# One opening block for two normalisations of a two-layer graph and attention network

### Which function is being tuned?

```python
edge_index = jnp.stack([src, dst])
xn = _layernorm(x, axis=-1)                                    # no gain, no shift
x = x + _L0_gnn_ref(xn, edge_index, L0_gnn_W, L0_gnn_b) \
      + _L0_mix_ref(xn[None], L0_mix_proj, L0_mix_ln1_g, L0_mix_ln1_b, ...)[0]
...
def _L0_gnn_ref(x, edge_index, W, b):
    ...
    h = x @ W
    msg = h[row] * norm[:, None]
    out = jax.ops.segment_sum(msg, col, num_segments=n) + b
    return out

def _L0_mix_ref(x, proj, ln1_g, ln1_b, ln2_g, ln2_b, W1, b1, W2, b2):
    def _layernorm(x, g, b):
        m = jnp.mean(x, axis=-1, keepdims=True)
        v = jnp.mean(jnp.square(x - m), axis=-1, keepdims=True)
        return (x - m) * jax.lax.rsqrt(v + LN_EPS) * g + b
    ...
    h = _layernorm(x, ln1_g, ln1_b)
    qkv = h.reshape(B, N, H, Dh).transpose(0, 2, 1, 3)
    q_p = _softmax_features(qkv, proj, is_query=True)          # uses 0.5 * sum(xn**2) of each head
    k_p = _softmax_features(qkv, proj, is_query=False)
    ...
    x = x + attn
    h2 = _layernorm(x, ln2_g, ln2_b)
    h2 = jax.nn.gelu(h2 @ W1 + b1, approximate=False) @ W2 + b2
    return x + h2
```

### What was edited?

The two blocks become one (`opening`). The variance of the normalised rows is v/(v+eps), where v is that of x, so both deviations come from one set of statistics (std0, std1, and r01 as one over their product). The rows are normalised once with both and turned once. Each turned tile is evicted twice by ScalarE: as it is, into F, for the weight of the graph network, whose product is scaled by std1 when it is taken; and with gain and shift folded in, chunk by chunk, into FT. VectorE makes the rows with gain and shift in HV, sums the squares that ScalarE makes from HV, and at the end normalises x again with the first deviation alone (`plain_rows`). The edge places are worked out in two halves (`count`, `put`), with their small product after tile 1 instead of tile 3. The scatters are cut in two parts, 40 columns in the block and 120 beside the attention.

```diff
-SCATTERED = (30, 60, EC)
+SCATTERED = (40, EC)
...
+SQUARES = {5: (0, 1), 6: (2, 3), 7: (4, 5), 8: (6, 7), 9: (8, 9)}
+def opening(nc, k, a):
+    stats, aggregated, root0, root1, small, normal, turned, stored = (
+        k.sem(f"ln0_{s}") for s in ("stats", "aggr", "root0", "root1", "small", "normal", "turned", "stored"))
+    weights, made, taken = (k.sem(f"features_{s}") for s in ("weights", "made", "taken"))
+    kept = [k.sem(f"features_kept{i}") for i in range(2)]
+    folds, affine, gained, rows, plain, squared, summed, ones = (
+        k.sem(f"heads_{s}") for s in ("folds", "affine", "gained", "rows", "plain", "squared", "summed", "ones"))
+    loaded, proj_turned, copied = (k.sem(f"proj_{s}") for s in ("loaded", "turned", "copied"))
+    k.edges_placed = k.lasting_sem("edges_placed")
     with ExitStack() as ctx:
-        HS = ctx.enter_context(nc.sbuf_tensor("HS_made", [PT, NT, D], F32))
-        W = ctx.enter_context(nc.sbuf_tensor("gcn_W", [128, KD, D], F32))
-
+        sb = lambda n, sh: ctx.enter_context(nc.sbuf_tensor(f"open_{n}", sh, F32))
+        W, HS, F = sb("W", [128, KD, D]), sb("HS", [PT, 4, D]), sb("F", [128, 2, KD, PT])
+        st, mv, std0, std1, r0, r01 = sb("st", [PT, NT, 2, 6]), sb("mv", [PT, NT, 2]), *(
+            sb(n, [PT, NT]) for n in ("std0", "std1", "r0", "r01"))
+        gc, gb, squares, pdup = sb("gc", [128, 2, KD]), sb("gb", [PT, 2, D]), sb("squares", [PT, 2, D]), sb("pdup", [128, 2, 2, DH0])
         edges = EdgePlaces(nc, k, a, ctx)
-        product = row_steps(k, W, (loaded, 16), made, stored)
-
-        def load(sp):
-            sp.dma_start(W[:], chunks_of(a["L0_gnn_W"])).then_inc(loaded, 16)
-            edges.load(sp)
-
-        def steps(pe, t):
-            if t == 4:
-                pe.wait_ge(stored, t - 1)
-                edges.bins.tensor(pe)
-            product(pe, t)
-
-        def save(sp):
-            edges.clear(sp)
-            for i in range(0, NT, 2):
-                sp.wait_ge(stored, i + 2)
-                send(sp, rows_of(k.features)[:, i:i + 2, :], HS[:, i:i + 2, :], kept)
-            sp.wait_ge(kept, BOTH * NT // 2)
-
-        def take(act, t):
-            act.wait_ge(made, t + 1)
-            act.activation(halves(HS[:, t, :]), later_bank(k, t), ACT.Copy).then_inc(stored, 1)
-
-        def scatter(pool):
-            pool.wait_ge(edges.cleared, BOTH)
-            pool.wait_ge(edges.bins.positioned, 1)
-            scatter_edges(pool, k, 0)
-
-        k.edges_placed = k.lasting_sem("edges_placed")
-        layernorm(nc, k, "ln0", k.X, k.XN, pieces=k.x_loaded,
-                  follow=Follow(steps, load=load, act=take, tail=save, finish=edges.vector, pool=scatter))
+        col = lambda ap: ap.rearrange("p (t o) -> p t o", o=1)
+        by_head = lambda ap: ap.rearrange("p (h d) -> p h d", d=DH0)
+        pair = lambda t: k.PS[0:PT, 2 + 2 * (t % 2):4 + 2 * (t % 2), 0:HALF]
+        with nc.Block() as block:
+            @block.sync
+            def _(sp):
+                edges.load(sp)
+                sp.dma_start(W[:], chunks_of(a["L0_gnn_W"])).then_inc(weights, 16)
+                with nc.allow_non_contiguous_dma(reason="one gain or shift per partition"):
+                    for i, v in enumerate(("L0_mix_ln1_g", "L0_mix_ln1_b")):
+                        sp.dma_start(gc[:, i, :], a[v].rearrange("(k p) -> p k", p=128)).then_inc(folds, 16)
+                for i, v in enumerate(("L0_mix_ln1_g", "L0_mix_ln1_b")):
+                    send(sp, gb[:, i, :], spread(a[v], D), affine)
+                for j in range(2):
+                    sp.dma_start(pdup[:, :, j, :], a["L0_mix_proj"].rearrange("(c p) d -> p c d", p=128)).then_inc(loaded, 16)
+                edges.clear(sp)
+                for i in range(NT // 2):
+                    sp.wait_ge(taken, 2 * i + 2)
+                    send(sp, rows_of(k.features)[:, 2 * i:2 * i + 2, :], HS[:, 2 * (i % 2):2 * (i % 2) + 2, :], kept[i % 2])
+                sp.wait_ge(kept[0], BOTH * 3)
+                sp.wait_ge(kept[1], BOTH * 2)
+            @block.gpsimd
+            def _(pool):
+                pool.memset(k.HV[:, :, :, DH0:DH0 + 1], 1.0).then_inc(ones, 1)
+                pool.wait_ge(edges.cleared, BOTH)
+                pool.wait_ge(edges.bins.positioned, 1)
+                scatter_edges(pool, k, 0)
+            @block.tensor
+            def _(pe):
+                def features(t):
+                    if t == 0:
+                        pe.wait_ge(weights, 16)
+                    pe.wait_ge(stored, t + 1)
+                    if t >= 2:
+                        pe.wait_ge(taken, t - 1)
+                    for h in range(2):
+                        for c in range(KD):
+                            mm = pe.matmul(pair(t)[:, h, :], F[:, t % 2, c, :], W[:, c, h * HALF:(h + 1) * HALF],
+                                           start=(c == 0), stop=(c == KD - 1))
+                    mm.then_inc(made, 1)
+                for t in range(NT):
+                    pe.wait_ge(normal, t + 1)
+                    if t >= 1:
+                        pe.wait_ge(stored, t)
+                    for c in range(KD):
+                        mm = pe.transpose(k.PS[:, c // 3, (c % 3) * PT:(c % 3 + 1) * PT],
+                                          k.XN[:, t, c * 128:(c + 1) * 128], k.ident[0:PT, 0:PT])
+                    mm.then_inc(turned, 1)
+                    if t >= 1:
+                        features(t - 1)
+                    if t == 2:
+                        edges.bins.tensor(pe)
+                    if t == 5:
+                        pe.wait_ge(loaded, 32)
+                        for c in range(2):
+                            mm = pe.transpose(k.PS[:, 7, c * 128:(c + 1) * 128],
+                                              pdup[:, c, :, :].rearrange("p a d -> p (a d)"), k.ident[:])
+                        mm.then_inc(proj_turned, 1)
+                features(NT - 1)
+            @block.scalar
+            def _(act):
+                def take(t):
+                    act.wait_ge(made, t + 1)
+                    if t >= 4 and t % 2 == 0:
+                        act.wait_ge(kept[t // 2 % 2], BOTH * (t // 4))
+                    act.activation(halves(HS[:, t % 4, :]), pair(t), ACT.Copy, scale=std1[:, t:t + 1]).then_inc(taken, 1)
+                act.wait_ge(aggregated, NT)
+                act.activation(col(std0[:]), mv[:, :, 1:2], ACT.Sqrt, bias=k.ln_eps[0:PT, :]).then_inc(root0, 1)
+                act.wait_ge(small, 3)
+                act.activation(std1[:], r01[:], ACT.Sqrt, bias=k.ln_eps[0:PT, :]).then_inc(root1, 1)
+                act.wait_ge(folds, 32)
+                act.wait_ge(root1, 1)
+                for t in range(NT):
+                    act.wait_ge(turned, t + 1)
+                    if t >= 2:
+                        act.wait_ge(made, t - 1)
+                    act.activation(F[:, t % 2].rearrange("p (a b) n -> p a b n", a=2),
+                                   k.PS[:, 0:2, 0:3 * PT].rearrange("p a (b n) -> p a b n", b=3), ACT.Copy)
+                    for c in range(KD):
+                        ins = act.activation(k.FT[:, c, t * PT:(t + 1) * PT],
+                                             k.PS[:, c // 3, (c % 3) * PT:(c % 3 + 1) * PT],
+                                             ACT.Identity, bias=gc[:, 1, c:c + 1], scale=gc[:, 0, c:c + 1])
+                    ins.then_inc(stored, 1)
+                    if t >= 1:
+                        take(t - 1)
+                    for i in SQUARES.get(t, ()):
+                        act.wait_ge(rows, i + 1)
+                        if i >= 2:
+                            act.wait_ge(summed, i - 1)
+                        act.activation(by_head(squares[:, i % 2, :]), k.HV[:, i, :, 0:DH0], ACT.Square).then_inc(squared, 1)
+                take(NT - 1)
+            @block.vector
+            def _(dve):
+                def heads(t):
+                    dve.tensor_tensor(k.HV[:, t, :, 0:DH0], by_head(k.XN[:, t, :]), by_head(gb[:, 0, :]), ALU.mult)\
+                        .then_inc(gained, 1)
+                    dve.wait_ge(gained, t + 1)
+                    dve.tensor_tensor(k.HV[:, t, :, 0:DH0], k.HV[:, t, :, 0:DH0], by_head(gb[:, 1, :]), ALU.add)\
+                        .then_inc(rows, 1)
+                def plain_rows(t):
+                    dve.wait_ge(turned, t + 1)
+                    dve.wait_ge(gained, t + 1)
+                    dve.tensor_scalar(k.XN[:, t, :], k.X[:, t, :], mv[:, t, 0:1], r0[:, t:t + 1],
+                                      ALU.subtract, ALU.mult).then_inc(plain, 1)
+                def sums(t):
+                    dve.wait_ge(squared, t + 1)
+                    dve.tensor_reduce(k.DG[:, t, :], by_head(squares[:, t % 2, :]), AX.X, ALU.add).then_inc(summed, 1)
+                for t in range(NT):
+                    if t % 2 == 0:
+                        dve.wait_ge(k.x_loaded[t // 2], BOTH)
+                    for h in range(2):
```

(108 more changed lines are left out.)

### Where does the old version spend its time?

How to read it: one execution, slowest core, us unless ns; L and a number is a source line. 1 busy time by engine, 2 the same in 40 slices (tenths; PEclk the granted TensorE clock), 3 DMA queues, 4 the chain that set the end, 5 groups by cost and what they waited for, 6 DMA issues and landing times. The chain is left out here.

```text
span 2026.2 us, 19290 instructions
## 1 busy us (share of the span) xinstructions
PE 1682.8 (83%) x6454; PEld 1025.6 (51%) x6455; DVE 981.3 (48%) x1959; ACT 623.2 (31%) x1142; POOL 388.4 (19%) x322
## 2 busy tenths in 40 slices
PE   5936999779896999499993599999897884789598
PEld 3624666446564555266662366555552232556365
DVE  5264555499995122311114421113687996556232
ACT  1116555355332111011110242001325773432111
POOL 0477774100000000144431000200000000000254
PEclk9967999989997999699997799999897996689699
DMA  5110001010201222744445600000300000034564
GB/s 143 46 34 2 2 2 3 23 41 1 71 6 63 93 93 76 236 119 128 126 123 128 205 1 0 0 1 0 109 0 1 1 1 11 3 123 152 165 175 128
DMA packets 87814, 133.42 MB, mean 66 GB/s; under 512 B 47504, under 2 KB 59768, under 8 KB 87484
## 3 DMA queue, kind: packets, MB, share of 16 engines
q1 hardware_dynamic: 52822, 84.73, 14.2%
q0 software_dynamic: 34912, 47.66, 9.1%
HBM read 101.80 MB, written 34.03 MB: 67 GB/s over the span
## 5 line engine op out<-in xcount | busy, mean ns | idle before, releaser
L477 POOL DMA_INDIRECT edge_list<-KEY,EPOS x160 | 198.2, 1239 | 126.4 <-issue 122.0
L1625 POOL DMA_INDIRECT moe_ring<-normal_rows,LT x40 | 48.5, 1213 | 670.7 <-DVE LT L1568 624.3
L1687 PE MATMUL PS<-moe_W,moe_ring 128*125 x480 | 165.6, 496 | 3.0 <-ACT moe_ring L1749 3.0
L1709 PE MATMUL PS<-moe_W,moe_ring 128*125 x480 | 161.7, 487 | 2.1 <-ACT moe_ring L1759 2.1
L2389 PE MATMUL PS<-lin_W,FT_layer 128*125 128x384 f32 x480 | 157.0, 490 | 5.0 <-PEq L2270 2.5
L541 PE MATMUL PS<-dst_hot,src_hot 125*125 125x500 bf16 (+1 forms) x630 | 122.4, 352 | 24.7 <-DVE dst_hot L644 24.7
L808 PE MATMUL PS<-XN_layer,gcn_block 125*125 125x384 f32 x400 | 135.7, 496 | 1.3 <-DVE XN_layer L871 1.3
L2389 PEld LDWEIGHTS PS<-lin_W,FT_layer 128*125 128x125 f32 x480 | 90.7, 189 | 71.3 <-issue 4.9
L1687 PEld LDWEIGHTS PS<-moe_W,moe_ring 128*125 128x125 f32 x480 | 88.7, 192 | 60.2 <-issue 7.6
L1807 DVE TENSOR_TENSOR moe_ring<-PS,moe_ring 125x768 f32<-125x768 f32 x40 | 38.3, 958 | 162.7 <-PE PS L1709 162.7
L541 PEld LDWEIGHTS PS<-dst_hot,src_hot 125*125 125x125 bf16 x630 | 83.3, 141 | 65.5 <-DVE dst_hot L644 27.4
(11 more groups left out here) (350 smaller groups left out, 2789.6 us busy)
## 6 DMA issues: line engine op xcount, KB each, us to landing
moe_W<-in_L_ffn_w_fc SPq DMA_DIRECT2D x8, 1152.0 KB, 7.8
moe_W<-in_L_ffn_w_proj SPq DMA_DIRECT2D x8, 1152.0 KB, 14.4
moe_W<-in_L_ffn_W SPq DMA_DIRECT2D x8, 1152.0 KB, 11.3
lin_W<-in_L_mix_w_qkv SPq DMA_DIRECT2D x3, 2304.0 KB, 22.6
normal_rows<-moe_rt_Z SPq DMA_DIRECT2D x20, 336.0 KB
moe_sum_YG<-y_rows SPq DMA_DIRECT2D x10, 672.0 KB
X<-in_x SPq DMA_DIRECT2D x5, 672.0 KB
gcn_features<-HS_made SPq DMA_DIRECT2D x5, 672.0 KB
```

The source lines that it names most:

```text
L477: pool.indirect_dma_start(out=k.edge_list, out_offset=bass.IndirectOffsetOnAxis(ap=k.EPOS[:, c:c + 1], axis=0), in_=k.KEY[:, c:c + 1], in_ ...
L1625: pool.indirect_dma_start(out=XG[:, g % 2, :], out_offset=None, in_=k.rows_dram, in_offset=bass.IndirectOffsetOnAxis(ap=LT[:, g:g + 1], ax ...
L1687: mm = pe.matmul(k.PS[0:PT, 2 + j % 2, 0:F0], XT[:, c, :], W1[:, bass.ds(e, 1), c, :].rearrange("p o n -> p (o n)"), start=(c == 0), stop= ...
L1709: mm = pe.matmul(k.PS[0:PT, 5 + h, 0:HALF], GT[:, c, :], W2[:, bass.ds(e, 1), c, h * HALF:(h + 1) * HALF].rearrange("p o n -> p (o n)"), s ...
```

### What were the times without the change?

| what | value |
|---|---|
| time, median of 3 runs | 2032.86 us (2030.47 to 2035.85) |
| profiled execution | 2027.97 us, span 2026.2 us |
| PE busy | 1682.8 us (83%) |
| DVE busy | 981.3 us (48%) |
| ACT busy | 623.2 us (31%) |
| POOL busy | 388.4 us (19%) |

### Did it help?

New time over old: 0.9764, so faster.

The changed kernel took 1984.31 us (median of 4 runs, 1982.02 to 1990.59) against 2033.36 us before (4 runs, 2030.47 to 2035.85; the table ahead of the prediction had three of them). The ratio is 0.9764, with a 95% interval of 0.9738 to 0.979. The profiled span went from 2026.2 to 1981.7 us. The two spans differ by 44.5 us and the medians by 49.1, because the profiled execution of before, at 2027.97 us, was itself under all of the runs that its median is taken from.

The account below looks back on a forecast made before the run. GpSimd's scatters were to end the merged block: forty from near 57 end at 118, plus 6 us slowing and 3 us to change blocks, so the attention begins near 127, 46 us earlier. Forecast 1,987 us, range 1,974 to 1,998.

Parts of the forecast that it names:

- all of the gain lies between the products and the attention, and nothing behind it moves: Last scatter of the first block to the attention: merging can remove 56.5 us; the attention and all behind it only move earlier.
- The scatters beside the attention: GpSimd beside the attention: its 120 scatters, at 1.49 us, end near 306, before the attention ends near 352.
- VectorE's new passes fit beside the products: Merged block: VectorE gains 20 tensor-tensor passes of 0.96 us, drops other work, fits under the products, ends near 115.
- ScalarE's evictions and squares hide behind the products: Merged block: later tiles' evictions hide behind the products, as ScalarE has 0.8 to 2.2 us a tile.
- the way to about 2,036 us: ScalarE's folded evictions and squares fall between the products, some 5 us on each of ten tiles; slower 0.02.
- GpSimd's forty scatters set the end of the block: Merged block: forty scatters at 1.49 us end at 118, about 6 us later with slowing; GpSimd sets the end.
- The slowing: Merged block: some scatters beside VectorE's tensor-tensor passes take 1.98 us instead of 1.49, about 6 us more.
- the start costs about 3.5 us: Ahead of the first product: the chain of roots and six folded evictions add about 3.5 us; TensorE ends near 115.
- the roots: Start of the block: five small VectorE operations and one of ScalarE add an estimated 1.3 us.
- the six folded evictions: Start of the block: the first product also waits for these on ScalarE, 2.19 us together.
- The places: Edge places ahead of the scatters: ready near 57 instead of 71.4, with the sums taken after tile 1.
- the change of blocks: Between the merged block's end and the attention: 3 us, so the attention begins near 127.

### Why was the prediction right?

The main cause is overlap. Before, the second normalisation ran in a block of its own behind the feature products. These are VectorE's rows of it in the kernel before, from its first statistics to its last operation:

```profile
120.28 9.29 DVE L235 BATCH_NORM_STATS2 ln_st<-XN_layer  x20 [47.49 <-PEq L203]
...
131.09 1.04 DVE L246 SCALAR_TENSOR_TENSOR H<-XN_layer,ln_mv,ln_gb 125x768 f32<-125x768 f32 x1
...
169.70 0.88 DVE L915 COPY proj<-PS 64x256 f32<-64x256 f32 x2
```

After, VectorE and ScalarE do what is left of it while TensorE multiplies. With the same work put back into a second block, and twenty scatters beside it, the kernel took 2018.1 us instead of 1984.3, and the attention began at 161.17 us instead of 128.29. So the 45.3 us by which the attention moved, from 173.57 to 128.29, divide at 161.17.

- **32.9 us (161.17 to 128.29) by overlap.** Taken apart, they are VectorE's 34.8 us of passes in a row and 3.0 us for one more change of blocks, less 4.9 us because the first block had thirty scatters instead of forty and ended sooner. Against the merged block with thirty scatters, where the attention began at 123.28 us, overlap is worth 37.9 us.
- **12.4 us (173.57 to 161.17) by doing less, net of a later start.** VectorE's second block shrank from 50.3 us (120.28 to 170.6) to 34.8, 15.5 us less, and began 3.1 us later. Of the 15.5 us, 10.8 are the second set of statistics and its roots, which had stood from 120.28 to 131.09 ahead of the first normalised row; the other 4.7 us were not taken apart.

Point by point:

- **That all of the gain lies between the products and the attention, and nothing behind it moves:** right, with 45.3 us gained of the 56.5 us between the last scatter of the old first block and the attention. From the attention's first table load to the first VectorE operation of the next stage it took 225.1 us before (173.57 to 398.71) and 225.2 after (128.29 to 353.50). The scatters beside the attention ended at 317.8 us; the prediction had them near 306, with neither slowed scatters nor the three longer waits of about 2.4 us that stood among them, and both are long before 353.
- **That VectorE's new passes fit beside the products:** right. It ended at 116.9 us, with 115 forecast, had 21.6 us of waits for squares, and 9.5 us of added statistics in those waits left the time at 1984.1 us. They are not quite free: some of them slowed scatters, as the point on the scatters says.
- **That ScalarE's evictions and squares hide behind the products:** right. Products follow one another every 8.4 us (59.77 to 68.16), as before (44.41 to 52.79), and no product waited for ScalarE once the first had begun, so the way to about 2,036 us did not come about.
- **That GpSimd's forty scatters set the end of the block:** right. They ended at 126.0 us where 124 was forecast; with thirty the attention began at 123.28 instead of 128.29 us. The slowing was put at 6 us: the scatters took 64.9 us (61.13 to 125.98) against 59.6 at 1.49 us each, 5.3 more. The way it came was only partly the one named: about 3.1 us are scatters slowed beside VectorE's passes, half of what was put down for them from a row beside other passes, with one scalar and two tensors; and 2.1 us a single longer wait ahead of the fortieth, which the prediction did not have. That their sum lies near 6 us is luck.
- **That the start costs about 3.5 us:** too small, and the one term that was clearly mis-sized. The first product began at 32.26 us instead of 25.95, 6.3 us later. Three rows of the changed kernel, the first turning, ScalarE's first eviction and the second turning, show the steps:

```profile
25.84 1.51 PE L801 MATMUL PS<-ident,XN_layer 125*128 125x125 f32 x6 [25.84 <-DVE XN_layer L890]
...
27.96 0.80 ACT L834 ACTIVATE open_F<-PS 128x750 f32<-128x750 f32 x1 [3.41 <-DMA open_gc<-in_L_mix_ln_b]
...
30.98 1.48 PE L801 MATMUL PS<-ident,XN_layer 125*128 125x125 f32 x6 [3.63 <-ACT FT_layer L837]
```

The turning began 2.45 us later (25.84 against 23.39): 1.1 us because the last piece of x arrived later, and 1.35 us for the roots, which had been put at 1.3 (the prediction counted five added VectorE operations; the trace has four). The piece of x was later by 0.7 to 1.5 us in all five kernels with the merged start; that the added transfers delayed it is likely and was not tested. Then ScalarE waited 0.6 us for the gains and shifts to arrive, the six folded evictions added 2.1 us, and the turning of the second tile, which waits for them and stands ahead of the first product, another 1.2 us. The places were ready at 60.1 us instead of 57 through the same delay, since their small product stands behind the second tile's.

These misses carried through: the attention was forecast near 127 us and began at 128.3; the change of blocks gave 0.7 us back, 2.3 us instead of 3. The forecast of 1,987 us then lay 2.7 us above the median. That closeness is partly luck: the attention moved 45.3 us where 46 were forecast, which alone would have given about 1,988 us, and the runs of the kernel before have medians of 2031.3 and 2033.4 us on two occasions.

Working the second deviation out of the first is a part of the gain of its own: with the statistics taken from the normalised rows again, ahead of the first turning, the kernel took 2001.57 us and the attention began 15.1 us later.

### What carries over to other kernels?

Price a pass by where it stands, not by what it takes: some 9.5 us of statistics were free in VectorE's waits beside the products, while the same passes with a normalisation, 16 us in all, moved the attention by 15.1 us when they stood ahead of the first turning. When blocks that begin only after every engine has ended are merged, write down each engine's end in the merged block; background work that can go elsewhere, here ten columns of scatters worth 5 us, should not be the last. At the start of a block, look for who waits for small loads issued behind large ones: here those of the gains and shifts landed at about 27.3 and 27.9 us, when the 2.3 MB weight issued ahead of them had landed (27.3 us).

### What did the runs show of the hardware that was not expected?

The gains and shifts of the fold are 3 KB each. Issued behind x and the weight they took 19.0 and 14.3 us to land, and SyncE needed 5.27 and 4.36 us to issue them:

```profile
L763 SPq DMA_DIRECT2D open_gc<-in_L_mix_ln_g x1: 5273/5273/5273, 8.3 to 8.3; - x1
L763 SPq DMA_DIRECT2D open_gc<-in_L_mix_ln_b x1: 4362/4362/4362, 13.6 to 13.6; - x1
...
DMA to landing us min/median/max: 14.3/16.7/19.0
```

Those rows are the tile's own view in the changed kernel (duration in ns, then start in us). The same kind of load at 398.67 us of the kernel before took 0.39 us to issue and 2.1 us to land, with nothing large ahead of it.

A scatter usually took 1.19 us, beside VectorE's sums too, and 1.56 us where it met VectorE's tensor-tensor passes. How long it took went by when it started. All nine scatters of the merged block that started inside such a pass, with its two inputs in SBUF, ended 1.04 to 1.07 us after that pass had ended: the one at 69.89 us started inside a pass that ended at 70.39, and ended at 71.45. The old normalising passes, with one scalar and two tensors, did the same: the scatter that took 1.68 us at 148.43 us ended 1.06 us after the pass that ran at its start (149.05). So 1.68 against 1.56 us goes by when the pass ended and not by its kind; one scatter beside a tensor-tensor pass took 1.69 us as well (79.95 us). One scatter of the kernel before does not fit (131.14 us, 1.19 us, started 0.05 us after its pass), and one of the merged block took 1.40 us at 112.01 with no two-input pass beside it; both stay open. The Trainium skill, "SBUF — State Buffer", section "Who interferes with whom", says that a VectorE instruction with two inputs in SBUF contends with a GpSimd instruction that reads SBUF, and that a tensor_reduce does not contend on trn2; the trace agrees, with 1.56 against 1.19 us.

The fortieth scatter came 2.43 us after the one before it had ended, instead of 0.30, in the changed kernel and in the two experiments that kept forty, always while the last features were being stored. The store is not what it goes with. Counted from the start of each run of scatters in one block, a wait of 2.3 to 3.0 us stands ahead of the 40th, the 79th and the 118th wherever a run is that long, in all six traces, the kernel before included (at 235.80 and 296.84 us, the 40th and 79th of its last hundred), and runs of thirty or fewer have none. The profile names no releaser and the cause stays open. A block with thirty-nine columns was not run; by these rows its last scatter would have ended at 122.4 us instead of 126.0, an estimate.
